# Constant bf16 matmuls at six places of a four-layer graph kernel

## The edit

At six places PE gets a run of matmuls of a constant: 8, 9, 20, 12 and 24 in layers 0 and 1, and 8 between layers 2 and 3. Each multiplies a bf16 constant by a broadcast column of 512 into a PSUM bank whose contents are not needed; the first real matmul into the bank starts it anew. No other engine waits for them, and they increment no semaphore. In `stay_warm` each goes through `slot(unit)`, with that unit's wait for an emptied slot, and each run stands in PE's program order ahead of the real work that follows it in the diff.

```diff
+            def stay_warm(unit, times):
+
+                any_16 = hh.ones[:, :].bitcast(BF16)
+                for _ in range(times):
+                    nc.tensor.matmul(slot(unit)[:, 0, :], any_16[:, 0:P], any_16[:, 0:1].to_broadcast([N, BANK]),
+                                     start=True, stop=True)
+
...
             nc.tensor.matmul(E6[:, 0:N], hh.ones[:, :], adjT[0:N, :], start=True, stop=True)\
                 .then_inc(S.rowsum_ps, 1)
+            stay_warm(AX, 8)
 
             pe.wait_ge(S.blocks_made, 1)
             pe.wait_ge(S.x_in[0], 16)
...
                 if (p, step) == (MAX_SKIP, 0):
                     serve(REFLECT_COLS // 4)
+                if (p, step) == (MAX_SKIP, 0):
+                    stay_warm(LSTM + u, 9)
                 if step == 0 and windows_done(p, tile):
                     pe.wait_ge(S.h_sb, windows_done(p, tile))
...
             for h in range(2):
                 open_for_seed(TOK + h)
+            stay_warm(TOK + 2, 20)
             for h in range(2):
                 out = slot(TOK + h)
                 pe.wait_ge(S.h_sb, NU)
...
+            stay_warm(WX, 12)
             pe.wait_ge(S.w1_in, 48)
             pe.wait_ge(S.blocks_made, 2)
...
                 last.then_inc(S.filled, 1)
+            stay_warm(X2 + 2, 24)
             for _ in eigen:
                 pass
...
+            for _ in range(8):
+                mm(ps[:, 0, :], ident[:, :].bitcast(BF16)[:, 0:P], ident[:, 0:1].bitcast(BF16)[:, 0:1].to_broadcast([P, BANK]),
+                   start=True, stop=True)
             for h in range(2):
                 for t in range(HALF):
                     pe.wait_ge(x3_sb, 4 * h + t + 1)
```

## What the kernel has to compute

```python
# 128 graphs of 64 nodes x 256 features; adj is 64 x 64
# layer 0: two graph convolutions, then LSTMs over windows of 1 to 4 nodes
h = relu(einsum('ts,bsh->bth', adj, x @ Wg0 + bg0))
h = relu(einsum('ts,bsh->bth', adj, h @ Wg1 + bg1))
for p in (1, 2, 3, 4):
    last = lstm_last(Wih[p-1], Whh[p-1], bias[p-1], windows_of_p_nodes(h))
    h[:, last node of each window] = last
x = layernorm(x + h)
# layer 1: three products with weights, each followed by one with adj * adj
x = layernorm(x + slconv(relu(slconv(relu(slconv(x, W1)), W2)), W3))
# layer 2: spectral, U holds the eigenvectors of the normalized Laplacian of adj
U = eigh(L_norm(adj)).eigenvectors
agg = einsum('mn,bnd->bmd', U.T, x)
x = layernorm(x + einsum('nm,bmd->bnd', U, relu(agg @ W1 + b1) @ W2 + b2))
# layer 3: attention over 512 edges, 4 heads
x = layernorm(x + edge_attention(x))
```

## Baseline

| | us |
|---|---|
| median of 3 runs | 540.22 (537.77 to 557.04) |
| the profiled execution: time | 538.67 |
| the profiled execution: span, slowest core | 536.9 |
| PE busy | 477.6 (89%) |
| VectorE (DVE) busy | 418.1 (78%) |
| ScalarE (ACT) busy | 172.7 (32%) |
| GpSimd (POOL) busy | 155.8 (29%) |

### One profiled run, no edit

One profiled execution on the slowest core, in us unless ns is written; L12 is line 12 of the kernel. 1 busy time (PEld: TensorE's weight loads), 2 busy tenths in 40 slices (PEclk: granted clock), 3 DMA queues, 4 the chain that ended last, 5 costly groups with the idle time before them and its releaser, 6 DMA issues. The chain is left out here.

```text
span 536.9 us, 8288 instructions; the slowest of 8 cores (532.6 to 536.9 us)
## 1 busy us (share of the span) xinstructions
PE 477.6 (89%) x2139; PEld 349.3 (65%) x2139; DVE 418.1 (78%) x2954; ACT 172.7 (32%) x361; POOL 155.8 (29%) x237
## 2 busy tenths in 40 slices
PE   2998999999999799997579989999995398998995
PEld 1667888888999678875356553444882365776573
DVE  3586988888888768878269999999999516595995
ACT  1325553215222223221372321111016122474335
POOL 2408443226233322240433330000003101300894
PEclk9998999999999989999578989999998598999998
DMA  6998000000000000000000000000000000500002
GB/s 156 311 327 280 3 1 2 1 2 2 1 2 0 2 1 2 1 2 1 0 2 0 2 0 1 1 1 1 1 2 1 10 1 0 111 7 0 1 1 79
DMA packets 12207, 17.67 MB, mean 33 GB/s; under 512 B 2816, under 2 KB 9344, under 8 KB 12160
## 3 DMA queue, kind: packets, MB, share of 16 engines
q1 hardware_dynamic: 8768, 14.51, 8.5%
q0 software_dynamic: 1664, 1.57, 1.6%
q10 hardware_dynamic: 1728, 1.07, 0.8%
HBM read 14.52 MB, written 1.05 MB: 29 GB/s over the span
## 5 line engine op out<-in xcount | busy, mean ns | idle before, releaser
L500 PE MATMUL ps_a<-arena,lstm_weights 128*128 128x256 f32 (+2 forms) x792 | 167.0, 364 | 3.5 <-POOL arena L404 2.6
L500 PEld LDWEIGHTS ps_a<-arena,lstm_weights 128*128 128x128 f32 x792 | 136.0, 193 | 19.2 <-POOL arena L404 3.0
L809 ACT ACTIVATE arena<-ps_a,w_bias 128x256 f32<-128x256 f32 (+2 forms) x126 | 46.5, 447 | 90.2 <-PE ps_a L500 90.2
L500 PE MATMUL ps_a<-arena,w 128*128 128x512 f32 x128 | 55.7, 594 | 0.0
L1000 DVE TENSOR_SCALAR ps_a<-ps_a 128x1 int32<-128x1 int32 x62 | 10.4, 167 | 54.5 <-PE ps_a L458 54.2
L500 PEld LDWEIGHTS ps_a<-arena,w 128*128 128x128 f32 x128 | 24.1, 190 | 29.9 <-issue 29.9
L734 ACT ACTIVATE arena<-ps_a 128x1024 f32<-128x1024 f32 x18 | 18.4, 1021 | 72.9 <-PE ps_a L500 72.9
L393 POOL TENSOR_TENSOR arena<-arena 128x256 f32<-128x256 f32 (+2 forms) x18 | 11.6, 642 | 92.6 <-ACT arena L809 92.6
L1163 DVE RECIPROCAL rc<-pivot 128x24 f32<-128x24 f32 x124 | 37.6, 303 | 0.0
L458 PE MATMUL ps_a<-M_and_identity 63*128 63x128 f32 (+61 forms) x124 | 31.0, 331 | 4.1 <-DVE M_and_identity L1054 3.9
L458 PEld LDWEIGHTS ps_a<-M_and_identity 63*128 63x128 f32 (+61 forms) x124 | 18.9, 190 | 23.6 <-DVE M_and_identity L1054 15.3
(11 more groups left out here) (423 smaller groups left out, 1023.9 us busy)
## 6 DMA issues: line engine op xcount, KB each, us to landing
lstm_weights<-in_WihT SPq DMA_DIRECT2D x4, 1024.0 KB, 12.8
lstm_weights<-in_WhhT SPq DMA_DIRECT2D x3, 1024.0 KB, 19.2
w<-in_L_W SPq DMA_DIRECT2D x1, 2048.0 KB, 26.3
w<-in_L_W SPq DMA_DIRECT2D x1, 1024.0 KB, 23.9
out<-lstm_weights SPq DMA_DIRECT2D x4, 256.0 KB, 2.4
x<-in_x ACTq DMA_DIRECT2D x1, 512.0 KB, 5.8
x<-in_x SPq DMA_DIRECT2D x1, 512.0 KB, 9.6
w_g<-in_Wg ACTq DMA_DIRECT2D x2, 256.0 KB, 8.8
```

The source lines that it names most:

```text
L500: ins = nc.tensor.matmul(out, lhsT, rhs, **flags)
L809: return a(GATE[:, (LSTM + u) % SLOTS, q, 0:n], gate_ps(LSTM + u, q, n), func, bias=bias[:, b:b + 1])
```

## Expected

It took the eigenproblem, passed between DVE and PE, to bound the first block. Terms: -3 - 1 + 3 + 0.6 + 3 = +2.6 us on about 539.5, so 542 us, range 537 to 546.

## On the chip

The edit cost 1.5% of the run time.

The changed kernel is slower: 1.0153 times the time before, 95% interval 1.0094 to 1.0211, which is 8.3 us of 540.22 us (5.1 to 11.4). Its lowest time was 548.43 us, that of before 537.77 us.

What follows compares the result with a forecast made beforehand.

Steps and rivals of the forecast that it cites:

- The chain: First block: the eigenproblem, passed between DVE and PE, bounds it, and layer 2 starts only when it ends.
- The nine in layer 0: At 182.3 us: nine bf16 matmuls need about 2 us, fit a wait of 2.35 us, and take 3 us off.
- The start: Start of the kernel: weight loads rather than the clock set the pace; 1 us off together with between layers 2 and 3.
- Between layers 2 and 3: Between layers 2 and 3: weight loads rather than the clock set the pace; 1 us off together with the start.
- The twenty at the end of layer 0: End of layer 0: at the low clock they end about 4 to 5 us after real work could start; cost 3 us.
- the full clock afterwards returns 1.5 us: Behind the twenty at the end of layer 0: full clock returns 1.5 us or so of the overrun.
- The twelve ahead of layer 1: Ahead of layer 1: they mostly fill two waits for DVE; cost 0.6 us.
- The twenty-four at the end of layer 1: End of layer 1: they delay the leftover eigenproblem matmul, DVE waits; cost 3 us, nothing returned.

## Afterwards

### Why the prediction missed

It forecast 542 us, 537 to 546, slower by 2.6 us. The direction was right, the size was not: the change cost 8.3 us.

**The main cause.** The twenty and the twelve constant matmuls around the end of layer 0 run at TensorE's low clock (the twelve on most cores), outlast the waits they were put into, and hold back the eigenproblem's small matmuls that stand behind them in PE's order. With both taken out the kernel took 1.0023 of the time before, against 1.0153 with all in place; each ratio is to runs of the kernel before taken with it, and the traces agree. From the reflection of five rows to the first matmul of the setup of the tridiagonal part, the stretch that holds both runs, it took 26.2 to 26.5 us before, 37.3 us on six of eight cores with the change (33.3 and 35.1 us on the other two), and 26.2 to 26.4 us again without them. The other part of the loss is the twenty-four at the end of layer 1: 0.9932 without all three, 1.0023 with the twenty-four alone among the long runs.

Point by point:

- **The chain.** That the eigenproblem, passed between DVE and PE, bounds the first block was right. The delays at its small matmuls reach layer 2 nearly whole: behind the setup of the tridiagonal part, the next hundred microseconds of the eigenproblem take 100.9 to 101.2 us on all cores before and 100.7 to 101.5 us after.
- **The nine in layer 0, forecast at 3 us off.** The mechanism and the size were right where it works: the three reflections around them, from the one of 22 rows to the one of 19, go from 15.5 us to 12.2. But it works only on some cores: four of eight in the changed kernel, and in the seven kernels with the nine 31 of 56 cores. On the others the clock falls all the same, and the slowest core is the time.
- **The start, forecast at under 1 us off.** The step said that weight loads and not the clock set the pace of small f32 matmuls. Wrong: 16 records of 128 x 128 took 3.67 us in the kernel before and 2.05 us after the constant ones at the start, and 24 such took 5.49 us at the low clock and 2.94 us at the full one. The profile's first record of the clock on that core is at 18.4 us and it reads 1.00 ahead of it; the pace, 0.23 us a record, is that of the low clock. The gain was 2.5 us on core 2, but that the eight constant matmuls made it is not shown: core 7 of the kernel before has the short stretch, 33.4 us and 2.05 us for the same 16 records, without them, and of the 56 cores with them 20 take 33.3 to 34.5 us and the others 35 us or more.
- **Between layers 2 and 3, counted in the same 1 us.** Nothing was gained: the rest of the kernel takes 88.3 us in both. The low clock costs nothing here, as the prediction said: the transposes at the start of layer 3 took 3.63 us for 16 records at 0.50, before, and 3.60 us at 1.00, after.
- **The twenty at the end of layer 0, forecast at 3 us on.** The overrun was named and nearly sized, 4 to 5 us against 5.4 to 5.7 measured; the prediction's own figures (start at 259.7, twenty times 0.43 us, real work due at 262.71) give 5.6 us. What failed is that "the full clock afterwards returns 1.5 us": after 8.7 us of matmuls without a gap the clock was still 0.50 and stayed there for the real work, and nothing came back. The low stretch was 24 us long in place of 17. In the kernel with the twenty and not the twelve, the stretch behind the twenty, up to the setup of the tridiagonal part, was 1 us longer than before on most cores rather than shorter.
- **The twelve ahead of layer 1, forecast at 0.6 us on.** This fits the full clock, at which they need about 2.7 us. On most cores they ran at the low one: 5.30 us behind the twenty, and still 4.2 to 4.9 us with the twenty taken out. The setup of the tridiagonal part came 2.4 to 3.2 us late by them alone. In the whole change the stretch with the twelve grew by 5.7 us on core 2, of which about 1 us is there with the twenty alone. The step assumed that filling a wait keeps the clock up. That held on 6 of 32 cores, where they took 2.78 us and delayed by 0.8 to 0.9 us as forecast where the twenty were out; on the others it did not.
- **The twenty-four at the end of layer 1, forecast at 3 us on, with nothing returned.** The delay at the matmul behind them was 3.1 us on every core, as forecast; up to 0.9 us came back by the next wait. By the ratios with and without them on one chip their price was some 4.9 us, more than the 2.3 us that the chain shows. One more cost, which the forecast did not have, is in the traces: on 14 of 48 cores with them, and on none of 16 without, the clock fell to 0.50 for 3.4 us late in layer 3, and layer 3 took 89.8 to 90.6 us in place of 88.3 to 89.0.

For core 2 the terms now sum to -2.5 - 3.2 + 5.4 + 5.7 + 3.1 - 0.9 = +7.6 us, beside a span that grew by 7.9 us. With the forecast's terms for the twenty and the twelve (3.6 us) in place of the measured 11.1 us, that sum is near zero. Those two terms are the miss, and one assumption is behind both: that constant bf16 matmuls of 64 rows raise or hold the clock. The twenty raised it on none of the 16 cores profiled with them, the twelve held it on 6 of 32, and the nine on 31 of 56.

The Trainium skill, page "TensorE: Matmul & The Clock Gate", section "What's actually happening", says that the clock is throttled by default and that activity releases it. The rows disagree for these matmuls at the end of layer 0 (0.50 throughout 8.7 us of them) and agree for f32 ones of 128 rows in the same place (0.50, then 0.69, then 1.00). The same page, in "Step-by-step: what each phase is for", says that matmuls stay in program order and only weight loads are pulled ahead; the eigenproblem's matmul that stood 3.1 us behind the twenty-four (L482) agrees.

### What to carry to other kernels

Before filling a wait on an in-order engine, find when the filling can start (here only once its PSUM slot was emptied, 3 us before the real work was ready) and count it at the clock of that moment; six matmuls fitted where twenty cost 5.4 us. Check in the first trace, on every core, that the filling changes the granted clock, since matmuls that do not are a pure delay. And read each gain the same way: a gain that half the cores have hardly moves a time that the slowest one sets.

### What the runs showed of the hardware that was not expected

- 64-row bf16 matmuls of a constant, back to back for 8.71 us, left the granted clock at 0.50 on 16 of 16 cores; five 128-row f32 matmuls of weights in the same place had it at 1.00 2.9 to 6.1 us after they began, on all eight cores. Which property matters stays open.
- The same program on eight cores takes the drop in the clock on some of them and not on others: 12.24 us on four cores and 15.4 to 15.5 us on the other four, in one execution, around the nine.
- A small f32 matmul record (128 x 128) takes 0.12 us at the full clock (2.94 us for 24) and 0.23 us at the low one (5.49 us), and its weight load shows 192 ns and 333 ns, each longer than the step from one record to the next. The f32 transposes of layer 3 are an exception: 3.60 us and 3.63 us for 16 records at the two clocks.
